# One exponential for both heads of a key tile in an attention kernel

**Profiler page.** The page is one execution under the profiler, slowest core; times in us unless marked ns, Lnnn a source line. Parts: engine busy times, 40 slices in busy tenths (PEclk is TensorE's granted clock), DMA queues, the critical chain, the costliest instruction groups (busy, mean ns, idle before and its releaser), DMA issues.

```text
span 1993.3 us, 38374 instructions
## 1 busy us (share of the span) xinstructions
PE 1887.6 (95%) x12032; PEld 844.6 (42%) x12032; DVE 1439.5 (72%) x3214; ACT 1239.3 (62%) x2010; POOL 1093.5 (55%) x460
## 2 busy tenths in 40 slices
PE   4799999999999987999988999999999999889999
PEld 1233333333333334666643333333333333356666
DVE  7466676676676888888875767766766766588886
ACT  5677666677667656444466676666776666544445
POOL 0577787877787781000005877888878888700000
PEclk7899999999999998999988999999999999989999
DMA  4111211111211211000001112211112111000000
GB/s 138 32 33 34 62 32 32 32 32 33 62 32 33 53 54 55 2 0 0 0 22 43 33 33 49 46 32 32 32 32 61 34 32 33 1 1 1 0 0 22
DMA packets 36357, 64.04 MB, mean 32 GB/s; under 512 B 6072, under 2 KB 17720, under 8 KB 36290
## 3 DMA queue, kind: packets, MB, share of 16 engines
q1 hardware_dynamic: 36290, 63.19, 13.5%
HBM read 11.66 MB, written 1.05 MB: 6 GB/s over the span
## 4 chain that ended last, share of the span: by engine, by line
PE 87%; DVE 6%; ACT 4%; issue 2%; DMA 0%; SPq 0%; POOL 0%; DVEq 0%; ACTq 0%; POOLq 0%
PE ps L558 23%; PE ps L486 12%; PE ps L487 10%; PE ps L515 7%; PE ps L1090 4%; PE ps L1091 3%; PE ps L1092 3%; PE ps L1072 3%; PE ps L574 3%; PE ps L1074 3%; PE ps L1073 3%; PE ps L567 3%; PE ps L1095 2%; PE ps L533 1%; PE ps L535 1%
## 5 line engine op out<-in xcount | busy, mean ns | idle before, releaser
L898 POOL TENSOR_TENSOR acc<-acc,pt 128x1024 f32<-128x1024 f32 x384 | 934.4, 2433 | 249.8 <-ACT pt L657 233.1
L657 ACT ACTIVATE pt<-ps 128x512 f32<-128x512 f32 x1024 | 530.1, 607 | 311.2 <-PE ps L487 306.5
L558 PE MATMUL ps<-pt,vb 128*64 128x512 f32 x2048 | 499.4, 608 | 6.2 <-ACT pt L657 6.2
L486 PE MATMUL ps<-heads 128*128 128x512 f16 x1024 | 393.9, 385 | 7.9 <-DVE mxp L840 6.7
L487 PE MATMUL ps<-heads 67*128 67x512 f16 (+1 forms) x1024 | 391.2, 382 | 0.0
L840 DVE CUSTOM_DVE_ANT_0 mabs<-ps,mabs 128x512 f16<-128x512 f32 x512 | 332.6, 686 | 69.2 <-ACT mabs L665 69.2
L1151 ACT ACTIVATE pt<-ps,now_b 128x512 f32<-128x512 f32 x288 | 189.5, 691 | 216.3 <-PE ps L1074 216.3
L665 ACT ACTIVATE mabs<-ps 128x1024 f16<-128x1024 f32 x256 | 264.8, 1034 | 64.7 <-PE ps L515 54.7
L861 DVE RECIPROCAL att<-ps 128x128 f32<-128x128 f32 x256 | 225.5, 923 | 31.1 <-PE ps L567 27.5
L486 PEld LDWEIGHTS ps<-heads 128*128 128x128 f16 x1024 | 100.4, 98 | 336.6 <-issue 150.2
L558 PEld LDWEIGHTS ps<-pt,vb 128*64 128x64 f32 x2048 | 124.6, 136 | 253.2 <-issue 179.8
(11 more groups left out here) (145 smaller groups left out, 2476.5 us busy)
## 6 DMA issues: line engine op xcount, KB each, us to landing
heads<-pair SPq DMA_DIRECT2D x160, 256.0 KB, 4.7
heads<-qh SPq DMA_DIRECT2D x32, 256.0 KB, 4.7
stage<-in_fw SPq DMA_DIRECT2D x16, 256.0 KB, 3.5
heads<-mrow SPq DMA_DIRECT2D x128, 1.0 KB
x<-in_x SPq DMA_DIRECT2D x4, 256.0 KB, 3.1
acc<-in_wa SPq DMA_DIRECT2D x2, 512.0 KB, 5.8
acc<-in_wb SPq DMA_DIRECT2D x2, 512.0 KB, 3.9
out<-x SPq DMA_DIRECT2D x4, 256.0 KB, 2.3
```

Source lines behind the costliest of these rows:

```text
L486: nc.tensor.matmul(o, hb[:, h, KA, keys], hb[:, h, QA, queries], start=True, stop=False)
L558: last = nc.tensor.matmul(ps[HD * h:HD * h + HD, 4, :], vb[b][:, kt, HD * h:HD * h + HD], pt[:, u % 4, h, :], start=(kt == 0), stop=(kt == ...
L657: nc.scalar.activation(pt[:, u % 4, h, :], ps[:, 2 * (u % 2) + h, :], ACT.Exp, scale=self.scale).then_inc(self.probs, 1)
L898: nc.gpsimd.tensor_tensor(acc[:, c], one, pt[:, u % 4], ALU.add).then_inc(self.summed, 1)
```

**Timings so far.**

| | before |
|---|---|
| median of three runs | 1997.06 us |
| the profiled execution's own time | 1995.36 us |
| its span | 1993.3 us |
| TensorE busy | 1887.6 us (95%) |
| VectorE busy | 1439.5 us (72%) |
| ScalarE busy | 1239.3 us (62%) |
| GpSimd busy | 1093.5 us (55%) |
| TensorE on the chain that ended last | 87% |
| granted TensorE clock, mean | 0.973 |

**Task.**

```python
q, k, v = projections of layernorm(x)            # (2, 16, 1024, 64)
scores = einsum('bhqd,bhkd->bhqk', q, k) * scale  # + a mask in attention a
p = softmax(scores, axis=-1)
att = einsum('bhqk,bhkd->bhqd', p, v)
x = x + att @ Wo + bo
```

**Change tried.** The loop over the two heads goes. One activation reads the two neighbouring banks of the key tile (128x1024) and writes both heads' halves of the `pt` tile. It waits for both heads' scores, and adds 2 to the semaphore `probs` when it ends, where each of the two had added 1.

```diff
-                for h in range(2):
-                    e.wait_ge(self.scores, 2 * U * n + 2 * u + h + 1)
-                    nc.scalar.activation(pt[:, u % 4, h, :], ps[:, 2 * (u % 2) + h, :], ACT.Exp,
-                                         scale=self.scale).then_inc(self.probs, 1)
+                k = 2 * (u % 2)
+                e.wait_ge(self.scores, 2 * U * n + 2 * u + 2)
+                nc.scalar.activation(pt[:, u % 4], ps[:, k:k + 2, :], ACT.Exp, scale=self.scale).then_inc(self.probs, 2)
```

**Estimate beforehand.** The prediction took TensorE to bound the attention stages. A 0.37 us later release in three steps of each of 30 iterations made 33 us, with nothing given back: 2029 us, 8 times in 10 between 2012 and 2042.

**Effect.** Slower: a run takes 2.8% more time than it did.

With the joint exponential the kernel takes 2051.36 us (median of four runs, 2048.03 to 2054.20) against 1994.95 us before (four runs): ratio 1.0282, 95% interval 1.0262 to 1.0303. It is 56 us slower, and the forecast was 34 us. The profiled execution took 2050.14 us, its span is 2048.1 us.

What follows compares the result with a forecast made beforehand.

Steps and rivals of the forecast that it cites:

- What bounds the stage: Attention stages: TensorE bounds, on 87% of the chain that ended last; ScalarE, busy 62% of the span, has room.
- The length of the joint exponential: ScalarE, each key tile: one exponential over 1024 columns takes about 1034 ns, saving some 0.05 us per tile.
- The late release in steps 3, 4 and 5: TensorE's next difference matmuls (L515) start some 0.37 us later in each step, with nothing to fill in: 33 us.
- Steps 2, 6 and 7: Shorter fillers in steps 2 and 6, losing 0 to 0.15 us; in step 7 projections fill the gap.
- GpSimd and VectorE trail TensorE and shift with it: Attention iterations: these two engines move along with TensorE; nothing seen there gives the 33 us back.
- 0.3 us more hides there: Steps 0, 1 and 7: exponentials end before the last projection matmul starts, so 0.3 us later hides behind projections.
- The strongest way to the other side: VectorE's maxima absorb the late release, ScalarE's 26 us saving partly reaches the path: about 1988 us; faster by over 0.3%: 0.04.

**Why the prediction was right in its main term and too small.**

The measured result: one exponential over both heads' scores per key tile takes the kernel from 1994.95 to 2051.36 us, 2.8% slower. **The main cause is that TensorE is released later in three of the eight steps of an iteration (steps 3, 4 and 5, which have nothing else for it to do), because the joint exponential waits for the second head's scores.** With the two exponentials per tile put back for the first tile of those three steps alone (three tiles of sixteen), the kernel takes 2009.9 us: 41 of the 56 us come back. With the old 512-column exponentials kept everywhere, but made to wait for both heads, it takes 2052.9 us: the wait costs, the instruction doesn't.

- **What bounds the stage: right.** TensorE bounds it, and ScalarE's 62% say nothing on the release of the next matmul. ScalarE's busy time fell by 22 us and the kernel became slower.
- **The length of the joint exponential: right.** 1022 ns, forecast from the 1034 ns of the absolute value over as many columns. The Trainium skill (ScalarE: Activation LUTs, "What ACT_TABLE_LOAD costs") puts an activation with immediate scale and bias at 186 ns + 0.833 ns per column. An estimate from that figure is 1039 ns for 1024 columns; the trace is within 2% of it.
- **The late release in steps 3, 4 and 5: right, a little small.** Forecast 0.37 us each, measured 0.38, 0.43 and 0.44 us, which is 1.25 us per iteration and 37.5 us in 30 iterations where the forecast had 33. The sum allowed 0.14 us for the two short gaps around the exponential, from the end of the score matmul to its start and from its end to the waiting matmul. In step 3 they took 0.15 us (0.09 and 0.06), in steps 4 and 5 0.23 us (0.10 and 0.13).
- **Steps 2, 6 and 7: right.** Steps 2 and 6 were to lose 0 to 0.15 us and step 7 nothing, and they took 5.49, 5.32 and 5.56 us where they had taken 5.50, 5.30 and 5.55.
- **The step that failed: "GpSimd and VectorE trail TensorE and shift with it", and with it "0.3 us more hides there" for steps 0 and 1.** The forecast's sum put everything outside steps 3 to 5 at nothing; step 1 lost 0.40 us per iteration, 12 us in all. The projections do hide the later exponentials of step 0 from TensorE (5.70 us in both kernels). But GpSimd's first add of the iteration waits for them too. It starts 0.38 us later in the step, while VectorE's ksum pair (a sum and a difference of two halves of the key projection, all in SBUF) starts 4.66 us after the start of step 0 in both kernels, because it hangs on the projections. The add then lies over the pair for longer, and the pair is held: its first instruction takes 1.24 us in place of 0.85 and ends 0.28 us after the add does in both kernels. The maxima behind it, and the scores of step 1 that wait for them, come 0.40 us later. With the add made to wait until the pair is done, and all exponentials joint, the pair takes 0.76 us in place of 1.58 and the kernel 2033.9 us in place of 2051.4. With the exponentials of step 0 alone split again it takes 2035.2 us. The Trainium skill (SBUF — State Buffer, "Who interferes with whom") says that a VectorE instruction with two SBUF inputs contends with a GpSimd instruction that reads SBUF, that the port pair they share is an exclusive lock, and that issue order decides which of the two is blocked. The trace agrees on both sides. The pair starts behind the add and ends 0.61 to 0.63 us after the add's end in every iteration that has both. And where the later exponential lets a VectorE multiplication start 0.07 us ahead of an add instead of 0.36 us behind it, the multiplication takes 0.69 us in place of 2.54 and the add 2.84 in place of 2.36.
- **The beginnings were left out of the sum.** Up to ScalarE's first copy of a value product in attention a it took 95.0 us (before 88.35), and from the last such copy of attention a to the first of attention b 339.9 us (before 334.15): 12.3 us together. With step 0 alone split again they took 89.8 and 335.7 us; with the first tiles of steps 3 to 5 split and step 0 joint, 94.1 and 340.0. So they hang on the exponentials of step 0. With two exponentials per tile kept, but made to wait for both heads, they took 93.5 and 339.6 us, so it is the wait, and not the instruction. In attention a a part of the loss is clock: from 80 to 90 us TensorE was granted 0.70, where it was 1.00, so part of that stretch runs at 1.2 GHz in place of 2.4 GHz, and eight value matmuls at 81.51 us take 3.68 us where the same eight took 1.94. In attention b the eight value matmuls at that place take 1.94 us in both kernels, and 5.7 us are lost all the same. How the loss divides among the small delays, and which of them tips the clock, wasn't separated.
- **The strongest way to the other side (VectorE's maxima absorb the late release, and the time saved on ScalarE reaches the path, about 1988 us)** didn't come about: in steps 3 to 5 no score matmul waited for the maxima. Each of these steps begins right behind TensorE's own value matmuls, so all of the delay was passed on.

The terms together, against 33 us in the forecast: 37.5 us for steps 3 to 5, 12 us for step 1, 12.3 us for the beginnings. From this go 6.5 us in attention a, where the kernel before had lost time near the end to late maxima, and 2.1 us behind the last copy, which leaves 53 of the 54.8 us between the spans. With step 0 and the first tile of steps 3 to 5 split again at once (eleven of sixteen tiles joint) the kernel takes 1997.6 us, ratio 1.0005 to before, interval 0.9994 to 1.0015. The forecast of 2029 us, and its range of 2012 to 2042 us, held the late release and had no term for the other two.

**What to carry to other kernels.**

Merging two instructions saves their fixed part and moves the release of the first half's readers to the end of the second half: list each reader of the first half (here the matmuls that reuse its bank) and ask what the waiting engine has to do meanwhile. Where it has other work the merge costs next to nothing (eleven of sixteen tiles), where it has none the whole shift is paid. Then follow the side readers as well: an engine off the path that starts 0.4 us later against work that didn't move can land on it, and what "shifts along" has to be checked instruction by instruction against what does not shift.

**What the runs showed of the hardware.**

- A VectorE tensor-tensor pair of 128x512 f16 from SBUF took 0.76 us with no GpSimd add beside it and 1.12 to 1.86 us when it started behind one (128x1024 f32, 2.35 us), ending 0.6 us after the add each time. The add that had started first showed no loss (2.35 and 2.36 us).
- The same contention has the other sign when VectorE starts first. A multiplication of 128x512 f32 took 2.54 us when it started 0.36 us behind an add, and 0.69 us when it started 0.07 us ahead of one, which then took 2.84 us in place of 2.36.
- ScalarE started 0.03 to 0.04 us after the matmul it waited for with a 512-column activation in steps 3 and 4, and 0.09 to 0.10 us after it with a 1024-column one over two banks.
- The load of the exponential's table stood at 45.02 us before the change, while ScalarE was waiting anyway; with the joint exponential it came at 51.52 us, after the wait for the scores, and put its 1.28 us in front of the first exponential. It stood early (45.0 to 45.3 us) in every kernel whose first exponentials are one per head, also in the one that waits for both heads, and late (51.4 to 51.5 us) in every kernel whose first exponential is joint. Why it moves isn't shown.
- In the first iteration of attention a TensorE sat idle for 1.84 us where it had been 1.23 us. From 79.2 us on its matmuls of 512 columns lasted 0.6 us in place of 0.38, and eight value matmuls 3.68 us in place of 1.94. The length of that one wait doesn't settle it: at the same place of attention b the kernel before sat idle for 1.96 us, and its eight value matmuls took 1.94 us.
